# Adjacency loads of a GNN kernel: one step of 1 MB per DMA, or two steps of 2 MB

**Profile.** The page is one execution under the profiler, slowest core; times in us unless marked ns, Lnnn a source line. Parts: engine busy times, 40 slices in busy tenths (PEclk is TensorE's granted clock), DMA queues, the critical chain, the costliest instruction groups (busy, mean ns, idle before and its releaser), DMA issues.

```text
span 839.3 us, 13498 instructions; the slowest of 8 cores (830.2 to 839.3 us)
## 1 busy us (share of the span) xinstructions
PE 651.8 (78%) x5358; PEld 544.9 (65%) x5358; DVE 563.8 (67%) x1137; ACT 267.1 (32%) x465; POOL 29.0 (3%) x28
## 2 busy tenths in 40 slices
PE   3697686766769888797888878877776879877886
PEld 2586574544548777686776767766665758766675
DVE  5587947666776766666676666756656567667667
ACT  4484306969920301203030120301202031223354
POOL 0006400000010000000000000000000000000000
PEclk9899698999999999999999999999999999999999
DMA  8999999999999999999999999999999999999991
GB/s 253 269 341 316 316 334 348 338 344 341 312 346 345 343 333 340 341 347 331 343 339 347 337 336 341 344 333 342 346 339 332 346 344 332 335 344 340 332 343 45
DMA packets 40334, 274.35 MB, mean 327 GB/s; under 512 B 4304, under 2 KB 5328, under 8 KB 7632
## 3 DMA queue, kind: packets, MB, share of 16 engines
q1 hardware_dynamic: 40272, 273.50, 96.3%
HBM read 272.96 MB, written 0.52 MB: 326 GB/s over the span
## 4 chain that ended last, share of the span: by engine, by line
DMA 70%; DVE 14%; ACT 6%; PE 5%; issue 4%; SPq 1%; DVEq 0%; ACTq 0%
DMA adj_in<-in_adj 70%; DVE eq L625 7%; PE agg_ps L858 3%; DVE xs L656 3%; ACT gt L394 2%; DVE stats L662 1%; ACT y L426 1%; ACT L394 1%; PE side_ps L840 1%; ACT L436 0%; SPq L319 0%; DVE stats L558 0%; ACT normed L372 0%; PE strip_ps L832 0%; DVE scale_deg L652 0%
## 5 line engine op out<-in xcount | busy, mean ns | idle before, releaser
L858 PE MATMUL agg_ps<-h,eq 128*128 128x257 f16 x4096 | 514.3, 281 | 158.9 <-DVE eq L625 153.8
L858 PEld LDWEIGHTS agg_ps<-h,eq 128*128 128x128 f16 x4096 | 399.4, 100 | 260.7 <-DVE eq L625 183.3
L625 DVE TENSOR_SCALAR eq<-adj_in 128x2048 f16<-128x2048 int32 (+1 forms) x258 | 315.9, 1227 | 222.5 <-DMA adj_in<-in_adj 219.7
L405 ACT ACTIVATE agg_raw<-agg_ps 128x257 f32<-128x257 f32 x63 | 23.4, 385 | 346.1 <-PE agg_ps L858 344.7
L889 PE MATMUL strip_ps<-y,prob 128*128 128x129 f32 x1024 | 125.1, 275 | 2.6 <-DVE prob L729 1.5
L889 PEld LDWEIGHTS strip_ps<-y,prob 128*128 128x128 f32 x1024 | 119.6, 192 | 4.2 <-issue 1.8
L729 DVE SCALAR_TENSOR_TENSOR prob<-r_row,g_col,mask 128x1024 f32<-128x1024 f32 (+1 forms) x66 | 82.5, 1252 | 2.9 <-issue 0.7
L394 ACT ACTIVATE gt<-adj_in,cst 128x2048 uint8<-128x2048 int32 x32 | 62.5, 1995 | 32.0 <-DMA adj_in<-in_adj 31.9
L656 DVE SCALAR_TENSOR_TENSOR xs<-agg_raw,scale_deg,xs 128x128 f32<-128x128 f32 x126 | 40.8, 379 | 1.5
L417 ACT ACTIVATE rstd<-mean_var,cst 128x4 f32<-128x4 f32 (+2 forms) x22 | 6.5, 296 | 110.1 <-DVE mean_var L665 110.1
L426 ACT ACTIVATE y<-xs,shift,rstd 128x128 f32<-128x128 f32 x63 | 26.5, 484 | 22.7 <-DVE shift L568 22.6
(11 more groups left out here) (90 smaller groups left out, 196.0 us busy)
## 6 DMA issues: line engine op xcount, KB each, us to landing
adj_in<-in_adj SPq DMA_DIRECT2D x255, 1024.0 KB, 17.1
xs<-in_x SPq DMA_DIRECT2D x1, 2048.0 KB, 17.3
xs<-in_x SPq DMA_DIRECT2D x2, 512.0 KB, 6.1
xs<-in_x SPq DMA_DIRECT2D x1, 1024.0 KB, 10.2
adj_in<-in_adj SPq DMA_DIRECT2D x2, 512.0 KB, 14.0
out_rows<-adj_in SPq DMA_DIRECT2D x2, 192.0 KB, 1.9
a_s<-in_a SPq DMA_DIRECT2D x2, 64.0 KB, 16.5
out_rows<-adj_in SPq DMA_DIRECT2D x1, 128.0 KB, 2.0
```

The lines of the kernel that those rows point to most:

```text
L405: nc.scalar.activation(agg_raw[:, k, :], agg_ps[:, bank_of(p, k), 0:HW], ACT.Copy).then_inc(agg_taken, 1)
L625: nc.vector.tensor_scalar(eq[:, g % EQ_RING, part], adj_in[:, g % ADJ_RING, part], 1.0, None, ALU.is_equal).then_inc(eq_made, 1)
L858: mm = nc.tensor.matmul(agg_ps[:, bank_of(p, i), 0:HW], eq[:, g % EQ_RING, k * width + i * P:k * width + (i + 1) * P], h[:, s * columns + ...
```

**Starting point.**

- median of 3 runs: 845.95 us (843.9 to 847.0)
- span of the profiled execution, slowest core: 839.3 us (830.2 to 839.3 over the cores)
- PE busy (matmul): 651.8 us, 78%
- DVE busy: 563.8 us, 67%
- ACT busy: 267.1 us, 32%
- DMA queue q1, share of 16 engines: 96.3%
- HBM read: 272.96 MB

**Reference program.**

```python
def gnn0(x, adj, W, b):                       # mean over neighbours
    a = (adj == 1).astype(x.dtype)
    deg = jnp.sum(a, axis=1, keepdims=True)
    return (jnp.einsum('ij,jf->if', a, x) / deg) @ W.T + b

def gnn1(h, adj, W, a):                       # graph attention
    wh = h @ W
    e = wh @ a[:128] + (wh @ a[128:]).T
    e = jnp.where(e > 0, e, 0.2 * e)
    e = jnp.where(adj > 0, e, -9e15)
    return jax.nn.elu(jax.nn.softmax(e, axis=-1) @ wh)

h = jnp.maximum(_layernorm(x, axis=-1), 0.0)
x = x + gnn0(h, adj, W0, b0)
h = jnp.maximum(_layernorm(x, axis=-1), 0.0)
x = x + gnn1(h, adj, W1, a1)
```

**Change tried.** The host stores two steps as one tile, so that each partition holds 16 KB in one row. One DMA loads 2 MB into two neighbouring slots of the same six, seen as three double slots. There are three semaphores for the double slots in place of six, each counted once for a pair. A double slot is loaded again once the comparison of its second step is done (and ScalarE's reading, for own steps). The last pair comes as one whole step and two halves. The four small loads of weights stand behind the first pair. All else stays.

```diff
--- before.py
+++ after.py
@@ -46,8 +46,8 @@
 def two_layer_gnn(nc, x, adj, w0t, b0, w1, a, out):
     D = x.shape[3]
     TJ = x.shape[2]
-    STEPS = adj.shape[0]
-    TILE = adj.shape[2]
+    STEPS = 2 * adj.shape[0]
+    TILE = adj.shape[2] // 2
     HALVED = [STEPS - 2, STEPS - 1]
     HALF_TILE = TILE // 2
     BLK = TJ * P
@@ -64,6 +64,7 @@
     PER_BANK = BANK // YW
     STRIP_BANKS = -(-OWN_TILES // PER_BANK)
     ADJ_RING, EQ_RING, GT_RING, PROB_RING, Y_RING = 6, 4, 2, 2, 4
+    PAIRS = ADJ_RING // 2
     X_PARTS = [2, 2, 4, 8]
     LN_GROUP = 2
     GROUPS = CHUNKS // LN_GROUP
@@ -225,7 +226,8 @@
         w1_loaded = [sem(f"w1_loaded{n}") for n in range(3)]
         b_loaded = sem("b_loaded")
         x_loaded = [sem(f"x_loaded{q}") for q in range(len(X_PARTS))]
-        adj_loaded = [sem(f"adj_loaded{r}") for r in range(ADJ_RING)]
+        adj_loaded = [sem(f"adj_loaded{r}") for r in range(PAIRS)]
+        half_loaded = sem("half_loaded")
         last_loaded = sem("last_loaded")
         out_stored = sem("out_stored")
         fills_made = sem("fills_made")
@@ -290,7 +292,10 @@
 
         def adj_wait(engine, g):
 
-            engine.wait_ge(adj_loaded[g % ADJ_RING], 16 * (g // ADJ_RING + 1))
+            if g < STEPS - 1:
+                engine.wait_ge(adj_loaded[g // 2 % PAIRS], 16 * (g // 2 // PAIRS + 1))
+            else:
+                engine.wait_ge(half_loaded, 16)
 
         def own_steps_upto(g):
             return len([s for s in OWN_STEPS if s <= g])
@@ -310,18 +315,21 @@
                 sp.dma_start(xs[:, first * TJ:(first + n) * TJ, :].rearrange("p (c t) d -> p c (t d)", t=TJ),
                              x[first:first + n].rearrange("c p t d -> p c (t d)")).then_inc(x_loaded[q], 16)
                 first += n
-            for g in range(STEPS):
-                if g >= ADJ_RING:
-                    eq_wait(sp, g - ADJ_RING)
-                    if own_steps_upto(g - ADJ_RING):
-                        sp.wait_ge(gt_made, own_steps_upto(g - ADJ_RING))
-                if g < STEPS - 1:
-                    sp.dma_start(adj_in[:, g % ADJ_RING], adj[g]).then_inc(adj_loaded[g % ADJ_RING], 16)
+            for q in range(STEPS // 2):
+                if q >= PAIRS:
+                    freed = 2 * (q - PAIRS) + 1
+                    eq_wait(sp, freed)
+                    if own_steps_upto(freed):
+                        sp.wait_ge(gt_made, own_steps_upto(freed))
+                slot = adj_in[:, 2 * (q % PAIRS):2 * (q % PAIRS) + 2, :].rearrange("p k f -> p (k f)")
+                if q < STEPS // 2 - 1:
+                    sp.dma_start(slot, adj[q]).then_inc(adj_loaded[q % PAIRS], 16)
                 else:
-                    for half, loaded in enumerate([adj_loaded[g % ADJ_RING], last_loaded]):
-                        part = slice(half * HALF_TILE, (half + 1) * HALF_TILE)
-                        sp.dma_start(adj_in[:, g % ADJ_RING, part], adj[g][:, part]).then_inc(loaded, 16)
-                if g == 0:
+                    sp.dma_start(slot[:, 0:TILE], adj[q][:, 0:TILE]).then_inc(adj_loaded[q % PAIRS], 16)
+                    for half, loaded in enumerate([half_loaded, last_loaded]):
+                        part = slice(TILE + half * HALF_TILE, TILE + (half + 1) * HALF_TILE)
+                        sp.dma_start(slot[:, part], adj[q][:, part]).then_inc(loaded, 16)
+                if q == 0:
                     sp.dma_start(w1_s[:], w1).then_inc(w1_loaded[0], 16)
                     sp.dma_start(a_s[:, 0, :], a[0].partition_broadcast(P)).then_inc(w1_loaded[1], 16)
                     sp.dma_start(a_s[:, 1, :], a[1].partition_broadcast(P)).then_inc(w1_loaded[2], 16)
@@ -1001,7 +1009,9 @@
                 first += n
             ordered[b] = np.concatenate(parts)
         in_maps.append({"in_x": np.ascontiguousarray(rows[order]),
-                        "in_adj": ordered.reshape(BLOCKS * BLOCKS, P, tj * blk), **shared})
+                        "in_adj": np.ascontiguousarray(
+                            ordered.reshape(BLOCKS * BLOCKS // 2, 2, P, tj * blk).transpose(0, 2, 1, 3)
+                        ).reshape(BLOCKS * BLOCKS // 2, P, 2 * tj * blk), **shared})
 
     nc = bacc.Bacc("TRN2", target_bir_lowering=False, num_devices=1, dynamic_dma_scratch_size=2048)
     arrays = {k: in_maps[0][k] for k in ("in_x", "in_adj", "in_w0t", "in_b0", "in_w1", "in_a")}
```

**Predicted.** The prediction took the adjacency loads to bound the kernel, their plateau set by memory the cores share. 846 us less 2.5 for larger packets plus 1.5 for the coarser ring gave 845 us, between 833 and 855.

**Effect.** New time over old: 1.0127, so slower.

| | before | after |
|---|---|---|
| median of 4 runs each | 844.92 us (843.0 to 847.0) | 856.17 us (852.29 to 859.45) |
| ratio, 95% interval | | 1.0127 [1.0107, 1.0146] |
| span of the profiled execution, slowest core | 839.3 us | 854.1 us |
| DMA queue q1, share of 16 engines | 96.3% | 95.2% |

A forecast was written before the change was run, and what follows sets the result against it.

The forecast's parts named there:

- The kernel is bound by the loads: Whole span: adjacency loads take 70% of the wait chain, q1 is busy 96.3%; PE and DVE alone cannot shorten 300-700 us.
- Packets of 16 KB: Adjacency loads: doubling packets from 8 KB gains 0 to 1% of the 96%, most likely 0.3%, about 2.5 us.
- The coarse ring: Double slots return only after both comparisons, leaving about 4 MB queued instead of 5; 1 to 2 us lost, residual and first fill.
- The end: Last loads, still in halves: costs about nothing.
- The strongest way to a slower end: Queue gaps at row-block boundaries, some 0.5 us in each of 16, with the start 854 us; slower by over 0.5%: chance 0.27.

**Why the prediction was wrong.**

**The main cause.** The changed kernel takes 11 us longer because a pair of steps becomes usable only when all of its 2 MB have landed. With this alone put into the old kernel (the first step of each pair made to wait for the second, everything else as it was, DMAs of 1 MB and single slots) the time went from 843.25 to 854.03 us. With only the other half, slots given back in pairs, it went to 845.72 us. The two costs, 10.8 and 2.5 us, less the gain of some 2 us that the step times give for the steady rate (below), make 11.3, beside the 11.25 measured (closer than the intervals warrant). The place is the first 96 of 256 steps: with pairs from step 96 on alone the kernel took 843.62 us, with pairs in steps 0 to 31 alone 5.9 us more than the old one, and in steps 32 to 95 alone 9.3 us more (both against 841.27 us for the old one on their chip).

**How a late arrival costs time in a kernel that waits for DMA anyway.** At a steady 340 GB/s it does not: the engines are idle for 3 us more, then do two steps in a row, and the queue stays full (a DMA share of 0.99 to 1.00 from 300 to 700 us in both kernels). But three times early on, the engines and not the DMA set the pace: in the first row block (steps 0 to 15), where PE of the old kernel is busy 19.38 of the 20 us from 40 to 60; at the first residual (DVE adds the layer's result to `x`), where DVE of the new one makes no comparison from 90.8 to 99.6 us; and in the own steps (32 to 63, the core's own rows), which ScalarE reads as well, busy 9.9 of each 10 us from 200 to 220. The timeline of ACT on core 7 of after, in the own steps:

```profile
210.74 3.90 ACT L402 ACTIVATE gt<-adj_in,cst 128x2048 uint8<-128x2048 int32 x2
214.62 0.69 ACT L468 ACTIVATE r_row<-side_ps,vmax 128x512 f32<-128x512 f32 x1
...
218.66 11.48 ACT L402 ACTIVATE gt<-adj_in,cst 128x2048 uint8<-128x2048 int32 x6
232.67 3.99 ACT L402 ACTIVATE gt<-adj_in,cst 128x2048 uint8<-128x2048 int32 x2 [2.53 <-DMA adj_in<-in_adj]
```

The same stretch on core 6 of before:

```profile
208.41 17.15 ACT L394 ACTIVATE gt<-adj_in,cst 128x2048 uint8<-128x2048 int32 x9
226.41 2.00 ACT L394 ACTIVATE gt<-adj_in,cst 128x2048 uint8<-128x2048 int32 x1 [0.85 <-DMA adj_in<-in_adj]
```

ScalarE is behind. In the old kernel it reads nine steps without a pause and then waits 0.85 us; in the new one it reads six in 11.5 us, has then emptied the ring and waits 2.5 us for the next pair. SyncE waits for a free slot in every stretch, and in the own steps it is ScalarE that it waits for (us in total, times, longest), after:

```profile
SPq L326 <- DVE eq L633: 650.0, 109, 14.5
SPq L323 <- ACT gt L402: 101.5, 16, 9.4
```

and before:

```profile
SPq L319 <- DVE eq L625: 599.0, 218, 9.6
SPq L317 <- ACT gt L394: 87.9, 32, 7.2
```

In such a stretch the queue runs empty for a while (a DMA share of 0.80 and 0.78 from 200 to 220 us on core 7 of after), so whatever makes the engines late makes the next load late, and little absorbs it. At each change from waiting for data to being behind, the engines begin the last pair up to one step's transfer (3.1 us for 1 MB at 340 GB/s) later. In the kernel with late arrival alone the delay of a pair's second step grows just there: 3.0 us at step 17, 6.1 at step 35, 9.0 at step 65, and then hardly more (9.1 at step 97, 10.1 at step 251). That the portions are the transfer time of one step is my reading of these numbers; it was not varied by itself.

**The loss does not need a lower clock.** The granted clock of TensorE, as a mean over a core's span, fell too, from 0.947 to 0.969 over the cores to 0.926 to 0.950. But with pairs from step 96 on it was 0.943 to 0.957 and the kernel took no longer, and with pairs in steps 0 to 31 alone it was 0.947 to 0.964, as in the old kernel, and 5.9 us were lost. How much of the 11 us passes through slower matmuls behind a hole was not separated.

**Point by point.**

- *The kernel is bound by the loads, and PE and DVE cannot shorten the steady stretch.* Right from step 96 on. Wrong as a picture of the whole: the average of 96.3% hid three early stretches in which the engines set the pace, and only there did the change act.
- *Packets of 16 KB bring 0 to 1%, likely 2.5 us.* Within the range, as far as it can be seen. From the comparison of step 128 to that of step 250 the two of the eight kernels that load this stretch by 2 MB took 378.4 and 377.8 us (medians over the cores), the six that load it by 1 MB took 379.7 to 380.4. That is about 2 us, or 0.5%, for 122 of the 256 steps. The profile's own windows point the other way (400 to 700 us: 340 to 341 GB/s over the cores before, 337 to 340 after), so no more is shown than that the two rates lie within 1% of each other; the kernel with pairs from step 96 on gained nothing in its time. The reason given, that equal packets of 8 KB moved at 359 GB/s from 35 to 40 us and at 334 from 45 to 50, was thin: 5 us hold less than two steps, and after the change the same stretches show 305 and 346. That the plateau did not move with the packet is what the runs show; that the shared memory sets it is not shown. The Trainium skill, "HBM Reference", Specifications (TRN2), puts the share of a core at about 358 GB/s where both cores of a memory stack stream; over stretches of 100 us from 300 to 700 us the trace stays below it, at 337 to 341 GB/s on the slowest cores of both kernels, with either packet.
- *The coarse ring costs 1 to 2 us, at the residual and the first fill.* This is the step that failed. The term was mis-sized, and it lacked its larger half. It counted what stays queued when a slot comes back late, 4 MB in place of 5; that half is real and measured 2.5 us alone. That the first step of a pair lands only with the second it counted for the very first pair and for no other, and this measured 10.8 us alone. And it looked at the residual and the first fill but not at the own steps, though the queue of before waited 87.9 us for ScalarE there; pairs in steps 32 to 95 alone cost 9.3 us.
- *The end costs about nothing.* Right: from the comparison of step 254 to the last instruction both kernels take 17.6 us (836.1 - 818.5 and 849.6 - 832.0).
- *The strongest way to a slower end: a gap at each of 16 row blocks, 854 us.* Near the measured 856 us by luck: the place is wrong, as a kernel with the ten blocks from step 96 on in pairs, with single steps in front, took 843.62 us against 843.25.

A rule of the Trainium skill, "DMA: Bandwidth & Descriptors", Rules for kernel authors, asks for at least 1 MiB in a DMA for full bandwidth. The trace agrees: the kernel before, with 1 MiB, ran within 1% of the steady rate that 2 MiB reached, 338 to 341 GB/s against 337 to 340 on the slowest cores. Doubling the DMA gained some 2 us by the step times, while its two costs measured 10.8 and 2.5 us, each by itself.

**What to carry to other kernels.**

A larger DMA is also a larger unit of waiting: here the engines could take the first step of a pair only when the whole 2 MB had landed. Before enlarging a DMA, look for the stretches where the DMA share falls below its plateau, since there the queue runs empty, and time by which a unit lands or is given back later can be paid in full; where the queue was always full, 160 steps in pairs cost nothing that could be measured. If large DMAs are wanted, use small units until the kernel has reached its steady state and large ones from there; in this kernel that lost nothing and gained nothing.

**What the runs showed of the hardware that was not expected.**

With a queue of several DMAs in flight, 1 MB in 8 KB packets and 2 MB in 16 KB packets moved within 0.7% of each other (379.7 to 380.4 us in six kernels, 378.4 and 377.8 us in two, for the same 122 steps), and 8 KB packets taken out of rows of 16 KB were as fast as contiguous ones (ratio 0.999 [0.9981, 1.0]). Halving the number of packets from 40334 to 22044 was worth next to nothing in bandwidth.
